# A Fourier neural operator with a token stack: order of the moving data in the transform along h, and buffers of the pixel MLP

## Chip, cores and metric

One core of a Trainium2 chip. The metric is the device time of one execution in microseconds (us); lower is better. TensorE (PE in the profile; PEld are its weight loads), VectorE (DVE), ScalarE (ACT), GpSimd (POOL) and the DMA queue of SyncE (SP) each run their own instruction stream and meet at semaphores. TensorE writes into eight PSUM banks of 512 float32 values a partition.

## What is computed

64 images of 64 x 64 pixels pass through a Fourier neural operator; its output, with text features, then passes through token stages (global attention, two mixtures of experts, head attention), which the change leaves alone. The operator, cut to what matters:

```python
h = layer_norm(x @ fc0_w + fc0_b, ln0_g, ln0_b)          # 64 images, 64 x 64, 32 channels
for i in range(4):
    x1 = spectral_conv(h, w1, w2)     # rfft2, 24 x 12 lowest modes times complex 32 x 32 weights, irfft2
    x2 = conv_w[i] @ h + conv_b[i]    # 32 x 32, per pixel
    h = layer_norm(x1 + x2)           # then gelu, except in the last layer
h = gelu(h @ fc1_w + fc1_b)           # 32 -> 128
h = gelu(h @ fc2_w + fc2_b)           # 128 -> 64
h = h @ fc3_w + fc3_b                 # 64 -> 1
```

## The kernel before

The operator works on an octet of 16 images at a time, four octets in all. A tile holds 4 images (4 x 32 channels on the 128 partitions), so an octet has 4 tiles of 4096 pixels each. All data is float32; the trace shows each float32 matmul as two passes, so two records of PE and two of PEld.

**A layer** (`layer_step`, run 16 times) goes through these steps on TensorE: `along_w` (L400 to L408) transforms along w; VectorE transposes the result from PSUM into `U` (`keep_u`, L688), so that h lies on the partitions, 64 rows for each of two tiles. `along_h` (L410 to L426) transforms along h: for each of two sides (pairs of tiles), two halves of the frequencies along w, and four images it issues four matmuls (real and imaginary table, two tiles on 64 rows each) of 192 columns, which are 32 channels x 6 frequencies. In memory a row of `U` has 32 adjacent channels for each value of k (frequency, real or imaginary), and successive values of k lie 64 elements apart; every second one is read. VectorE transposes each pair of images out of PSUM into `MB` (L702). In `along_h` the second side of a half uses banks that the transposes of the first have to free (`v_kept`); the first side uses banks of `U`'s second side (`u_kept`). Then come the mixing of the channels with the spectral weights (L464), which waits for 6 and then for 8 of the pairs of transposes, the inverse transforms (L479, L500), and the last one together with the 32 x 32 convolution (L514, L515), whose banks are normalised as they come: mean of squares by a matmul (L388), roots and squares on ScalarE (L576 to L582), products on VectorE (L639 to L648). The weights of the next layer are fetched by SP's queue when a mixing is over.

**The pixel MLP** (`mlp`, once an octet) makes 32 iterations of 4 x 512 pixels. TensorE in iteration i: fc1 of chunk i (L530, four matmuls on 32 rows each, into banks 0 to 3), fc2 of chunk i-1 (L540, four matmuls in two pairs, into banks 4 and 5), and in odd iterations from 3 on fc3 of two chunks (L550, into bank 6 or 7). ScalarE in iteration i: two GELUs of fc1's output, each over two banks and into half of `H1` (L609), and one GELU of fc2's output of chunk i-1 into one of two buffers `H2` (L615). `H1` has one buffer: the GELU of a pair waits until fc2 of the chunk before has read that pair. VectorE brings fc3's output out (L723) and, from iteration 8 on, splits the 32 pieces of the next octet's pixels into bfloat16 parts (five operations a piece, L667 and L669), 4 pieces in 3 iterations. The next octet starts when VectorE is through with both. The order of work on each engine is written out by hand; nothing is planned at run time. Storage is reused by hand as well: `SR` is 10 chunks of 512 elements (`SQ` its first five, `RS` its last five), which the normalisations use; of `YT0`, with 3072 elements a partition, the first 2048 hold pixels of the next octet during the MLP.

Of the kernel before, what the change touches and what calls it, by code (L numbers as in the profile page):

```python
# [26 lines left out]
CHUNK = 512  # L27
# [193 lines left out]
def operator(nc, din, hid, prm, tab, fc0c, fc1g, n_oct=N_OCT):  # L221
# [4 lines left out]
    with ExitStack() as ctx:  # L226
# [75 lines left out]
        HALF_KX = MODES // 2  # L302
        REPEAT = 2

        H1 = SQ[:, 0:4, :]
        H2 = [RS[:, 0:2, :], RS[:, 2:4, :]]


        BANKS = ((2, 3, 4, 7), (0, 1, 5, 6))
# [65 lines left out]
        def _(pe):  # L375
# [21 lines left out]
            def layer_step(it, n):  # L397
# [12 lines left out]
                def along_h(side, half):  # L410
                    for img in range(TILE_IMG):
                        if img % 2 == 0:
                            if side == 0:
                                pe.wait_ge(u_kept, it * 16 + 8 + 4 * half + img + 2)
                            else:
                                pe.wait_ge(v_kept, it * 8 + 2 * half + img // 2 + 1)
                            pe.sem_inc(passed, 1)
                        for ri in range(2):
                            for g in range(PAIR):
                                rows = slice(SIDE * g, SIDE * g + SIDE)  # L420
                                bank, at = BANKS[half][2 * (img // 2) + g], HALF_KY * CH * (img % 2)
                                k0 = 2 * HALF_KY * half + ri
                                frm = U[side][rows, img, :, k0:k0 + 2 * HALF_KY - 1:2]
                                mm = pe.matmul(PS[:, bank, at:at + HALF_KY * CH], t(f"fh{ri}")[rows, :], frm, start=(ri == 0), stop=(ri == 1))  # L424
                        if img % 2 == 1:
                            mm.then_inc(v_mm, 1)  # L426
# [93 lines left out]
            def mlp(octet):  # L520

                b, o = octet * NM, octet * NO
                for i in range(NM + 3):
                    if i < NM:
                        g, j = i // CHUNKS, i % CHUNKS
                        if i >= 1:
                            pe.wait_ge(fc1_act, 2 * (b + i))
                        for im in range(TILE_IMG):
                            rows = slice(CH * im, CH * im + CH)
                            mm = pe.matmul(PS[:, im, :], fc1g[rows, :], Z[rows, g, CHUNK * j:CHUNK * (j + 1)], start=True, stop=True)  # L530
                            if im % 2 == 1:
                                mm.then_inc(fc1_mm, 1)
                    if 1 <= i <= NM:
                        k = i - 1
                        if k >= 1:
                            pe.wait_ge(fc2_act, b + k)
                        for pair in range(2):
                            pe.wait_ge(fc1_act, 2 * (b + k) + pair + 1)
                            for s in range(2):
                                mm = pe.matmul(PS[64 * s:64 * s + 64, 4 + pair, :], q("fc2"), H1[:, 2 * pair + s, :], start=True, stop=True)  # L540
                            mm.then_inc(fc2_mm, 1)
                    if i >= 3 and i % 2 == 1:
                        m = (i - 3) // 2
                        pe.wait_ge(fc2_act, b + 2 * m + 2)
                        if m >= 2:
                            pe.wait_ge(fc3_kept, o + m - 1)
                        for odd in range(2):
                            for pair in range(2):
                                at = CH * (2 * odd + pair)
                                mm = pe.matmul(PS[at:at + CH, 6 + m % 2, :], q("fc3"), H2[odd][:, pair, :], start=True, stop=True)  # L550
                        mm.then_inc(fc3_mm, 1)
# [10 lines left out]
        @block.scalar  # L562
        def _(act):
            def norm(n, func):

                def finish(k):
                    act.wait_ge(norm_done, n * NCH + JN * (k + 1))
                    act.activation(half_of(ZT, k), half_of(ZT, k), func, bias=vecs[:, 2:3], scale=vecs[:, 1:2]).then_inc(z_done, 1)

                act.wait_ge(vecs_ready, n + 1)  # L570
                for c in range(NCH + LAG):
                    if c < NCH:
                        act.wait_ge(y_done, n * NCH + c + 1)
                        if c >= YB:
                            act.wait_ge(norm_done, n * NCH + c - YB + 1)
                        act.activation(SQ[:, c % YB, :], PS[:, c % YB, :], ACT.Square, bias=vecs[:, 0:1]).then_inc(sq_done, 1)  # L576
                    if c >= LAG:
                        v = c - LAG
                        act.wait_ge(var_done, n * NCH + v + 1)
                        act.activation(RS[:, v % YB, :], PS[:, YB + v % VB, :], ACT.Abs_reciprocal_sqrt, bias=epsb[:, 0:1]).then_inc(root_done, 1)  # L580
                        act.wait_ge(root_done, n * NCH + v + 1)
                        act.activation(SQ[:, v % YB, :], RS[:, v % YB, :], ACT.Square, bias=epsb[:, 1:2], scale=0.5 ** 0.5).then_inc(half_square_done, 1)  # L582
                    for k in range(HALVES):
                        if FINISH_AT[k] == c and func is not None:
                            finish(k)

            def layer_step(it, n, func):
                for part in range(2):
                    act.wait_ge(mix_mm, it * 2 + part + 2)
                    keep_mix(act.copy, part, 0)  # L590
                    keep_mix(act.copy, part, 2).then_inc(mix_kept, 1)
                act.wait_ge(y_turned, it * 4 + 2)
                for unit in T_ON_ACT:
                    act.wait_ge(t_mm, it * 8 + unit + 1)
                    keep_t(act.copy, unit).then_inc(t_kept, 1)
                for u in range(1, 16, 2):
                    act.wait_ge(tt_mm, it * 16 + u + 1)
                    act.copy(TT[0:HBLK * KRI, u // 4, 4 * (u % 4):4 * (u % 4) + 4, :], PS[0:HBLK * KRI, TT_BANKS[u], :].rearrange("p (a n) -> p a n", a=4)).then_inc(tt_kept_odd, 1)
                norm(n, func)

            def mlp(octet):
                b, o = octet * NM, octet * NO
                for i in range(NM + 1):
                    if i < NM:
                        for pair in range(2):
                            act.wait_ge(fc1_mm, 2 * (b + i) + pair + 1)
                            if i >= 1:
                                act.wait_ge(fc2_mm, 2 * (b + i - 1) + pair + 1)
                            act.activation(H1[:, 2 * pair:2 * pair + 2, :], PS[:, 2 * pair:2 * pair + 2, :], ACT.Gelu, bias=q("fc1b")).then_inc(fc1_act, 1)  # L609
                    if i >= 1:  # L610
                        k = i - 1
                        act.wait_ge(fc2_mm, 2 * (b + k) + 2)
                        if k >= 2:
                            act.wait_ge(fc3_mm, o + k // 2)
                        act.activation(H2[k % 2], PS[:, 4:6, :], ACT.Gelu, bias=q("fc2b")).then_inc(fc2_act, 1)  # L615

            act.wait_ge(prepared, 1)
            with act.Fori(0, n_oct) as octet:
                norm(octet * NORMS, ACT.Identity)
                with act.Fori(0, LAYERS - 1) as layer:  # L620
                    layer_step(octet * LAYERS + layer, octet * NORMS + 1 + layer, ACT.Gelu)
                layer_step(octet * LAYERS + LAYERS - 1, octet * NORMS + LAYERS, None)
                mlp(octet)

        @block.vector
        def _(dve):
# [63 lines left out]
            def layer_step(it, n, layer, last):  # L690
# [4 lines left out]
                for side in range(SIDES):  # L695
                    for half in range(2):
                        for pair in range(TILE_IMG // 2):
                            dve.wait_ge(v_mm, it * 8 + 4 * side + 2 * half + pair + 1)
                            for g in range(PAIR):
                                frm = PS[:, BANKS[half][2 * pair + g], 0:2 * HALF_KY * CH].rearrange("p (b c k) -> p b k c", b=2, c=CH)  # L700
                                b0 = TILE_IMG * (PAIR * side + g) + 2 * pair
                                kept = dve.transpose(MB[:, HALF_KY * half:HALF_KY * (half + 1), b0:b0 + 2, :].rearrange("p k b x -> p b k x"), frm)  # L702
                            kept.then_inc(v_kept, 1)
# [1115 lines left out]
```

## Time and profile before

| what | value |
|---|---|
| three executions | 6276.37, 6293.59, 6297.55 us; median 6293.59 |
| the profiled execution, its own time | 6281.86 us |
| its span in the trace | 6280.1 us |
| TensorE busy | 5188.4 us (83%), 48958 instructions |
| TensorE weight loads | 3082.8 us (49%) |
| ScalarE busy | 3491.3 us (56%) |
| VectorE busy | 3442.5 us (55%) |
| GpSimd busy | 136.6 us (2%) |
| mean granted TensorE clock | 0.93 of full |
| transform along h, first of 16 | 220.15 to 241.44 us |
| pixel MLP, first of 4 | 929.97 to 1080.0 us |
| end of the last pixel MLP | about 3975 us |

The profiled execution's own time is 1.8 us above its span (start and end of the program lie around it) and 0.2% below the median. The trace names each group of instructions by line and engine; "out<-in" are names of tiles in the program, so `U` and `MB`, which are views of `ZW`, appear as ZW, and `H1` and `H2` as SR.

### The profile page before, as it was taken

Reading aid. Unit: us, or ns where it says so; the run is one execution under the profiler, and the core shown is the slowest. Engines: PE = TensorE matmul, PEld = TensorE weight load, DVE = VectorE, ACT = ScalarE, POOL = GpSimd, SP = SyncE. Lnnn points to the kernel's source line nnn. Section 1 sums busy time; section 2 is a strip of 40 time slices with the busy share of each in tenths; the row PEclk is TensorE's granted clock in tenths of the full one; section 3 lists DMA queues with packets and bytes.
Section 4 is the critical chain, followed back from the end, with each engine's and each line's share of the span. In section 5 each row is a group of like instructions: output and inputs, shape, how many; then the busy total and the mean of one; then the engine's idle time right before and its main releaser. Section 6 shows DMA issues by size and latency. Waiting matters only on the chain. (4 is left out here: it accounts for less than half of the span.)

```text
span 6280.1 us, 120647 instructions
## 1 busy us (share of the span) xinstructions
PE 5188.4 (83%) x48958; PEld 3082.8 (49%) x48958; DVE 3442.5 (55%) x4681; ACT 3491.3 (56%) x5936; POOL 136.6 (2%) x21
## 2 busy tenths in 40 slices
PE   1888897788997789997689988499999995678576
PEld 0576671466772367773277773133333332256222
DVE  7666756777666776666866666500000003576655
ACT  2555657456646566446665547466666664345343
POOL 0000000100000000000000000000000000000000
PEclk9999999899999899999899999799999998899799
DMA  2000010000001100001000001100000000030000
GB/s 98 31 31 1 31 52 36 31 5 27 31 1 56 38 25 31 31 1 56 32 31 31 31 1 55 36 1 2 1 1 1 1 1 1 1 33 4 1 1 16
DMA packets 46368, 140.98 MB, mean 22 GB/s; under 512 B 38033, under 2 KB 40273, under 8 KB 41041
## 3 DMA queue, kind: packets, MB, share of 16 engines
q1 hardware_dynamic: 45840, 133.08, 6.0%
q8 instruction: 437, 7.16, 0.5%
q14 instruction: 91, 0.74, 0.0%
HBM read 127.36 MB, written 6.98 MB: 21 GB/s over the span
## 5 line engine op out<-in xcount | busy, mean ns | idle before, releaser
L1083 ACT ACTIVATE E<-att_ps 128x512 f32<-128x512 f32 x1278 | 750.3, 593 | 376.6 <-PE att_ps L1034 376.4
L514 PE MATMUL PS<-Z,conv_now 128*128 128x128 f32 x4096 | 805.3, 278 | 12.3 <-DVE Z L639 12.3
L515 PE MATMUL PS<-tab,ZW 96*128 96x128 f32 x4096 | 804.0, 278 | 0.0
L388 PE MATMUL PS<-SR,tab 128*128 128x512 f32 x1280 | 703.6, 636 | 118.9 <-ACT SR L576 89.9
L514 PEld LDWEIGHTS PS<-Z,conv_now 128*128 128x128 f32 x4096 | 667.0, 194 | 253.0 <-issue 218.4
L1034 PE MATMUL att_ps<-queries,XP 64*64 64x512 f32 x5112 | 723.6, 597 | 34.5 <-issue 32.2
L1046 PE MATMUL att_ps<-E,XB 64*64 64x512 f32 x5112 | 720.6, 605 | 18.7 <-ACT E L1083 11.7
L639 DVE SCALAR_TENSOR_TENSOR Z<-PS,vecs_now,SR 128x512 f32<-128x512 f32 x640 | 478.5, 748 | 412.7 <-ACT SR L580 412.7
L515 PEld LDWEIGHTS PS<-tab,ZW 96*128 96x128 f32 x4096 | 632.9, 194 | 0.0
L576 ACT ACTIVATE SR<-PS,vecs_now 128x512 f32<-128x512 f32 x640 | 435.7, 682 | 215.7 <-PE PS L515 192.0
L1098 DVE COPY sums_feature<-att_ps 128x512 f32<-128x512 f32 x18 | 12.4, 691 | 937.3 <-PE att_ps L1046 937.3
L324 ACT COPY ZW<-PS 128x384 f32<-128x384 f32 x64 | 53.8, 983 | 828.6 <-PE PS L464 828.6
L580 ACT ACTIVATE SR<-PS,epsb 128x512 f32<-128x512 f32 x640 | 437.2, 683 | 79.4 <-PE PS L388 79.0
L582 ACT ACTIVATE SR<-SR,epsb 128x512 f32<-128x512 f32 x640 | 462.1, 722 | 20.8
L648 DVE SCALAR_TENSOR_TENSOR Z<-SR,Z 128x512 f32<-128x512 f32 x640 | 454.9, 713 | 0.0
L642 DVE SCALAR_TENSOR_TENSOR SR<-PS,SR 128x512 f32<-128x512 f32 x640 | 440.7, 689 | 1.3
L1034 PEld LDWEIGHTS att_ps<-queries,XP 64*64 64x64 f32 x5112 | 249.9, 134 | 343.4 <-issue 329.8
L1046 PEld LDWEIGHTS att_ps<-E,XB 64*64 64x64 f32 x5112 | 174.9, 132 | 444.0 <-issue 439.9
L406 PE MATMUL PS<-ZW,tab 32*32 32x512 f32 x4096 | 217.3, 886 | 198.5 <-DVE ZW L634 133.6
L609 ACT ACTIVATE SR<-PS,prm 128x1024 f32<-128x1024 f32 x256 | 271.2, 1110 | 190.9 <-PE PS L540 175.5
L424 PE MATMUL PS<-ZW,tab 64*128 64x192 f32 x2048 | 341.2, 504 | 0.0
L388 PEld LDWEIGHTS PS<-SR,tab 128*128 128x128 f32 x1280 | 210.1, 201 | 192.4 <-ACT SR L576 165.1
(248 smaller groups left out, 7291.2 us busy)
## 6 DMA issues: line engine op xcount, KB each, us to landing
WS<-in_spec SPq DMA_DIRECT2D x16, 4608.0 KB, 14.6
ZW<-in_pix SPq DMA_DIRECT2D x20, 2048.0 KB, 14.9
tpr<-in_tokprm SPq DMA_DIRECT2D x1, 2939.0 KB, 9.5
att<-XP SPq DMA_DIRECT2D x9, 256.0 KB, 4.0
mha_v<-att SPq DMA_DIRECT2D x8, 288.0 KB, 9.1
result<-H SPq DMA_DIRECT2D x1, 2240.0 KB, 12.0
hid<-in_txt SPq DMA_DIRECT2D x4, 308.0 KB, 3.9
hid<-Z SPq DMA_DIRECT2D x64, 16.0 KB
```

Of the source, the lines that this page charges most:

```text
L388: pe.matmul(PS[:, YB + v % VB, :], t("mean"), SQ[:, v % YB, :], start=True, stop=True).then_inc(var_done, 1)
L514: pe.matmul(block, conv[:, :], pixels(ZT, c)[:, HBLK * k:HBLK * k + HBLK, :], start=True, stop=False)
L515: mm = pe.matmul(block, TT[0:HBLK * KRI, g, 4 * j + k, :], table, start=False, stop=True)
L576: act.activation(SQ[:, c % YB, :], PS[:, c % YB, :], ACT.Square, bias=vecs[:, 0:1]).then_inc(sq_done, 1)
L580: act.activation(RS[:, v % YB, :], PS[:, YB + v % VB, :], ACT.Abs_reciprocal_sqrt, bias=epsb[:, 0:1]).then_inc(root_done, 1)
L582: act.activation(SQ[:, v % YB, :], RS[:, v % YB, :], ACT.Square, bias=epsb[:, 1:2], scale=0.5 ** 0.5).then_inc(half_square_done, 1)
L639: dve.scalar_tensor_tensor(out=pixels(ZT, c), in0=of_bank(PS[:, c % YB, :]), scalar=vecs[:, 0:1], in1=of_bank(RS[:, c % YB, :]), op0=ALU.a ...
L642: dve.scalar_tensor_tensor(out=SQ[:, c % YB, :], in0=PS[:, YB + c % VB, :], scalar=LN_EPS, in1=SQ[:, c % YB, :], op0=ALU.add, op1=ALU.mult ...
L648: dve.scalar_tensor_tensor(out=z, in0=of_bank(SQ[:, v % YB, :]), scalar=1.5, in1=z, op0=ALU.subtract, op1=ALU.mult).then_inc(norm_done, 1)
L1034: mm = pe.matmul(ps[H2 * side:H2 * side + H2, j % 4, :], XF[r:r + H2, at:at + H2], Q[r:r + H2, half, :], start=True, stop=True)
L1046: mm = pe.matmul(ps[to:to + H2, 4 + 2 * half + r, :], X[rows, j, :], E[rows, j % 4, :], start=(p == 0), stop=(j >= NJ - 2))
L1083: act.activation(E[:, j % 4, :], ps[:, j % 4, :], ACT.Exp, accum_out=SUM[:, j, bass.ds(n, 1)]).then_inc(weighed, 1)
```

## The change

It has three parts. In `along_h` the 192 columns of each matmul are read with the frequencies outside and the channels inside; the result in PSUM has that order too, and VectorE's transposes (L702) read it accordingly. In the MLP `H1` has two buffers, so the GELU of chunk i waits for fc2 of chunk i-2; they lie in `SR`, and `H2` moves into the rest of `SR` and the free last third of `YT0`. And TensorE's fc1 of chunk i waits for the first GELU of chunk i-1 before its first two matmuls, for the second before the other two, where it waited for both before all four.

```diff
@@ -302,8 +302,8 @@
-        H1 = SQ[:, 0:4, :]
-        H2 = [RS[:, 0:2, :], RS[:, 2:4, :]]
+        H1 = [SR[:, 0:4, :], SR[:, 4:8, :]]
+        H2 = [SR[:, 8:10, :], YT0[:, :, :, :].rearrange("p y b x -> p (y b x)")[:, 2048:3072].rearrange("p (a n) -> p a n", n=CHUNK)]
@@ -420,7 +420,7 @@
                                 k0 = 2 * HALF_KY * half + ri
-                                frm = U[side][rows, img, :, k0:k0 + 2 * HALF_KY - 1:2]
+                                frm = U[side][rows, img, :, k0:k0 + 2 * HALF_KY - 1:2].rearrange("p c k -> p k c")
                                 mm = pe.matmul(PS[:, bank, at:at + HALF_KY * CH], t(f"fh{ri}")[rows, :], frm, start=(ri == 0), stop=(ri == 1))
@@ -523,9 +523,9 @@
-                        if i >= 1:
-                            pe.wait_ge(fc1_act, 2 * (b + i))
                         for im in range(TILE_IMG):
+                            if i >= 1 and im % 2 == 0:
+                                pe.wait_ge(fc1_act, 2 * (b + i) - 1 + im // 2)
                             rows = slice(CH * im, CH * im + CH)
@@ -537,7 +537,7 @@
-                                mm = pe.matmul(PS[64 * s:64 * s + 64, 4 + pair, :], q("fc2"), H1[:, 2 * pair + s, :], start=True, stop=True)
+                                mm = pe.matmul(PS[64 * s:64 * s + 64, 4 + pair, :], q("fc2"), H1[k % 2][:, 2 * pair + s, :], start=True, stop=True)
@@ -604,9 +604,9 @@
                             act.wait_ge(fc1_mm, 2 * (b + i) + pair + 1)
-                            if i >= 1:
-                                act.wait_ge(fc2_mm, 2 * (b + i - 1) + pair + 1)
-                            act.activation(H1[:, 2 * pair:2 * pair + 2, :], PS[:, 2 * pair:2 * pair + 2, :], ACT.Gelu, bias=q("fc1b")).then_inc(fc1_act, 1)
+                            if i >= 2:
+                                act.wait_ge(fc2_mm, 2 * (b + i - 2) + pair + 1)
+                            act.activation(H1[i % 2][:, 2 * pair:2 * pair + 2, :], PS[:, 2 * pair:2 * pair + 2, :], ACT.Gelu, bias=q("fc1b")).then_inc(fc1_act, 1)
@@ -697,7 +697,7 @@
-                                frm = PS[:, BANKS[half][2 * pair + g], 0:2 * HALF_KY * CH].rearrange("p (b c k) -> p b k c", b=2, c=CH)
+                                frm = PS[:, BANKS[half][2 * pair + g], 0:2 * HALF_KY * CH].rearrange("p (b k c) -> p b k c", b=2, c=CH)
```


## Rows read from the trace of the kernel before

**Rows 1.** The page: span, and busy time of each engine over it.
```profile
span 6280.1 us, 120647 instructions
...
PE 5188.4 (83%) x48958; PEld 3082.8 (49%) x48958; DVE 3442.5 (55%) x4681; ACT 3491.3 (56%) x5936; POOL 136.6 (2%) x21
```

**Rows 2.** The page's costliest groups: busy us, mean ns, idle time before, releaser.
```profile
L514 PE MATMUL PS<-Z,conv_now 128*128 128x128 f32 x4096 | 805.3, 278 | 12.3 <-DVE Z L639 12.3
L515 PE MATMUL PS<-tab,ZW 96*128 96x128 f32 x4096 | 804.0, 278 | 0.0
L388 PE MATMUL PS<-SR,tab 128*128 128x512 f32 x1280 | 703.6, 636 | 118.9 <-ACT SR L576 89.9
...
L609 ACT ACTIVATE SR<-PS,prm 128x1024 f32<-128x1024 f32 x256 | 271.2, 1110 | 190.9 <-PE PS L540 175.5
```

**Rows 3.** Busy time by stage; columns: start:end, length, five engines, clock, DMA.
```profile
220.15:241.40 21.25, 21.25 (x133) 13.70 (x128) 10.87 (x18) 0.00 (x0) 0.00 (x0) 0.97 0.00 1
...
929.97:1080.00 150.03, 115.38 (x640) 29.14 (x640) 95.77 (x176) 100.03 (x96) 0.00 (x0) 0.97 0.10 40
967.45:1074.71 107.26, 84.03 (x480) 21.08 (x472) 92.84 (x173) 75.52 (x73) 0.00 (x0) 1.00 0.01 3
```

**Rows 4.** Timeline of the first transform along h: start, length, engine, line.
```profile
220.15 21.36 PE L424 MATMUL PS<-ZW,tab 64*128 64x192 f32 x128
220.34 3.74 DVE L688 STREAM_TRANSPOSE ZW<-PS 128x512 f32<-128x512 f32 x4 [0.91 <-PE PS L406]
...
238.94 1.05 DVE L702 STREAM_TRANSPOSE ZW<-PS 128x384 f32<-128x384 f32 x2 [1.58 <-PE PS L424]
...
241.44 0.33 PE L464 MATMUL PS<-ZW,WS 128*64 128x64 f32 x2
```

**Rows 5.** Single lines: duration in ns min/median/max, first and last start.
```profile
L424 PE MATMUL PS<-ZW,tab x2048: 500/502/686, 220.2 to 3689.6; 64*128 64x192 f32 x187
...
L514 PE MATMUL PS<-Z,conv_now x4096: 271/275/582, 283.8 to 3816.3; 128*128 128x128 f32 x196
...
L540 PE MATMUL PS<-SR,prm x1024: 592/592/1115, 936.3 to 3970.9; 128*64 128x512 f32 x171
...
L406 PE MATMUL PS<-ZW,tab x4096: 584/1052/1059, 195.2 to 3667.9; 32*32 32x512 f32 x196
...
L464 PE MATMUL PS<-ZW,WS x4608: 293/312/338, 241.4 to 3709.5; 128*64 128x64 f32 x192
```

**Rows 6.** Timeline of the MLP in the first octet, columns as in rows 4.
```profile
993.73 0.31 PEld L530 LDWEIGHTS PS<-Z,fc_gained 32*128 32x128 f32 x8 [1.33 <-ACT SR L609]
...
995.99 2.12 ACT L609 ACTIVATE SR<-PS,prm 128x1024 f32<-128x1024 f32 x2 [1.31 <-PE PS L540]
...
998.00 1.11 ACT L615 ACTIVATE SR<-PS,prm 128x1024 f32<-128x1024 f32 x1
...
998.16 1.14 PE L530 MATMUL PS<-Z,fc_gained 32*128 32x512 f32 x8 [1.42 <-ACT SR L609]
...
999.24 1.94 PE L540 MATMUL PS<-SR,prm 128*64 128x512 f32 x8
...
1000.42 2.12 ACT L609 ACTIVATE SR<-PS,prm 128x1024 f32<-128x1024 f32 x2 [1.31 <-PE PS L540]
...
1001.11 1.06 PE L550 MATMUL PS<-SR,prm 128*32 128x512 f32 x8
```

**Rows 7.** Timeline of the end of that MLP.
```profile
1074.89 1.94 PE L540 MATMUL PS<-SR,prm 128*64 128x512 f32 x8 [1.50 <-ACT SR L615]
...
1076.87 1.11 ACT L615 ACTIVATE SR<-PS,prm 128x1024 f32<-128x1024 f32 x1 [2.11 <-PE PS L540]
```

**Rows 8.** The same timeline: fc3 in iteration 9, VectorE's last pieces and output.
```profile
974.51 1.07 PE L550 MATMUL PS<-SR,prm 128*32 128x512 f32 x8
...
1065.51 0.42 DVE L667 CAST ZW<-ZW 128x512 bf16<-128x512 f32 x1
...
1073.96 0.75 DVE L723 TENSOR_SCALAR Z<-PS,prm 128x512 f32<-128x512 f32 x1
```

## The prediction

> **What bounds the kernel now.** I read the page's head and groups first, then the durations of single lines, then the timeline of the two stages that the change touches, then the busy time of those stages. TensorE is busy for 83% of the span [rows 1], but a share over everything decides nothing. Two stages matter; both are gone by about 3980 us, and the token stages behind them are not touched.
>
> The first is the transform along h. It runs 16 times (4 octets, 4 layers), and each run is one unbroken stream of TensorE: 64 matmuls of 192 columns, recorded as two passes each, from 220.15 until the mixing matmuls start at 241.44, 21.3 us [rows 4]. VectorE, which turns each pair of images, is busy for only 10.9 us of it [rows 3] and waits for TensorE. So TensorE's time per matmul is the stage's time. 128 records in 21.36 us, two at a time (there are two groups of 64 rows), is a slot of 21.0/64 = 0.328 us for two records.
>
> The second is the pixel MLP, 32 iterations in each of 4 octets, 150.0 us an octet [rows 3]. In it ScalarE is busy for 100.0 and VectorE for 95.8, TensorE for 115.4: none is full, so the period is a chain. The GELU of fc1 starts at 995.99 and again at 1000.42: 4.43 us an iteration [rows 6]. The chain is fc2's first pair, GELU of fc1 (two pieces, 1.0 us apart), GELU of fc2, fc2 again. fc1's GELU may not overwrite its single buffer before fc2 has read it: ScalarE is idle for 190.9 us ahead of L609 over the four octets [rows 2].
>
> **Part A: moving data with the channels inside.** Now 6 frequencies, 512 bytes apart, are the innermost elements of what TensorE reads; after, 32 adjacent channels are. What does the trace say of such reads? Matmuls on contiguous data at the full clock last 592 ns for 512 columns (L540) and 275 ns for 128 (L514, which reads runs of 32 adjacent elements, as the new form does) [rows 5]. That is 317 ns for 384 columns, 0.826 ns a column, and a fixed tail of 169 ns. 192 columns should take 328 ns in all and 0.160 of slot. L424 takes 502, so 0.333 of slot, 1.73 ns a column [rows 5]. L464, whose innermost elements lie 256 bytes apart, takes 312 for 64 columns, 2.2 ns a column. L406 reads runs of 16 adjacent channels in sixteen tiles at once and reaches 584 for 512 columns where the clock is full; its median of 1052 leaves 883 beside 415 without the tail, the lower clock level [rows 5]. So it is the distance between elements that doubles L424, not the row groups and not the length of a run.
>
> The stage's gain: 64 x (0.328 - 0.160) = 10.75 us. Three things take from it. (1) The clock: the granted clock was 0.97 in the first such stage [rows 3], some 1.3 us at 1.2 GHz, where 192 columns take 0.32 on contiguous data too; 4 slots don't gain, 0.65 us, and in other stages less: 0.4. (2) The fourth pair of images must wait for the last transpose of U, which ends at 220.34 + 3.74 = 224.08, 3.9 us after the start [rows 4]; TensorE gets there after 3 x 8 x 0.160 = 3.9 us, so 0.2 is lost. (3) VectorE's 16 transposes, 0.525 us each as they are now [rows 4], can start at 224.08 only, and end 8.4 later, 12.4 after the stage's start. The mixing needs the sixth of eight pairs (12 transposes, 3.9 + 6.3 = 10.3 us) and TensorE itself is free at about 10.8: a near tie, costing nothing. The second half of the mixing waits for all eight, and comes 8.8 us later. Their source is now contiguous too; I cost this at nothing, since what hides the transposes is TensorE's 10.8 us. Were they as slow as L688's 3.74/4 = 0.94 us [rows 4], the twelfth would end at 15.2 and the gain would be 6 us instead of 10; were they free, it would still be 10.2. Net 10.15 x 16 = **162 us**. Bounds for the size: 0 and 172.
>
> **Part B: two buffers for fc1's output.** It removes the wait of GELU(i) for fc2(i-1); it adds no instruction. What is late next? fc2's output still has one pair of banks, so fc2(i) waits for fc2's GELU(i-1), and that GELU waits for fc2(i). This chain stands in the trace at the end of the stage, where no fc1 is left: fc2 starts at 1074.89, its GELU at 1076.87, 1.98 us [rows 7]; add the GELU's 1.11 and the 0.13 from its end (998.00 + 1.11) to fc2 at 999.24 [rows 6]: 3.22 us. In every second iteration the GELU also waits for fc3, since fc3 reads the buffer that it writes: 1.87 from fc2's start to fc3's (999.24 to 1001.11), 1.06 of fc3, some 0.05, 1.11 and 0.13 [rows 6]: 4.22. Two iterations take 7.44 where they took 8.86. ScalarE's three GELUs need 3.0 each iteration, TensorE's streaming the same, both below. That would be 16 x 1.42 = 22.7 us an octet.
>
> But VectorE has work of its own here: from iteration 8 on it splits the next octet's 32 pieces of pixels. Three pieces take 1073.96 - 1065.51 = 8.45 us, 2.82 each [rows 8]. After the output of fc3 in iteration 9, 30 pieces and 12 outputs of at most 0.75 follow: 84.6 + 9.0 = 93.6 us. That fc3 starts at 974.51 [rows 8] and comes about 5.5 us sooner; it ends at 970.1, its output at 970.9, VectorE at 1064.5, against 1080.0 now. TensorE and ScalarE would be done by 1058. TensorE has two banks for fc3, so the lag (up to 7 us) never reaches it, but the next octet waits for VectorE. Gain 15.5 to 16.5 an octet, 16 x 4 = **64 us**. Bounds: 0 and 4 x 22.7 = 91.
>
> **Part C: fc1's banks released by pairs.** It gains where TensorE is idle between the two GELUs. By then it is still in fc2 (1.87 us from the GELU's end, while the second GELU ends 2.0 after it), so nothing: 0 to 0.1 an iteration, hidden by VectorE's splits anyway. The moved H2 changes addresses only.
>
> **Sum.** 162 + 64 = 226 us off the profiled execution's 6281.9: 6056. That execution lies 0.2% below the median of 6293.6, by which it would be 6068. I say 6060. Two versions of this kernel can be told apart by about 0.3%, 19 us.
>
> **Rivals.**
> *Weight loads serialise.* Every matmul loads 128 columns of weights anew. Streaming 128 columns takes 275 - 169 = 106 ns [rows 5]. If a load held its path as long, and the two loads of a slot went one after the other, a slot would need 0.213: gain 64 x 0.115 = 7.4 us a stage, 118 in all, and 6282 - 118 - 64 = 6100. Against: eight loads into four row groups pass in 0.31 us [rows 6], less than half of 8 x 0.106. Chance 8%. The Trainium skill (TensorE: Matmul & The Clock Gate, section "Back-to-back issue gap") says that in a stream of loads and matmuls the spacing is set by both. The same page's "LDWEIGHTS (loading the stationary operand)" puts a load at its columns over 1.2 GHz, 107 ns here; laid end to end, its loads give 6100, side by side 6056.
>
> *The distance isn't the cause*, but two streams of 64 rows share something: part A gives nothing, 6218. L406 at 584 speaks against it [rows 5]. 4%.
>
> *Part B gives nothing*: the chain through fc2's single pair of banks or VectorE costs more than I read. 6282 - 162 = 6120. For it: all three engines are loaded to two thirds. 6%.
>
> *Slower: TensorE's clock.* The place is the normalisations behind the transform, where TensorE streams through L514, L515 and L388. If the shorter stage with its waits for VectorE's transposes left the clock at 1.2 GHz, those lines (805 + 804 + 704 us) would cost up to their own time again [rows 2]; it turns the result once about 245 us more of that work, 11%, runs at half. That gives over 6300. Against: the clock was 1.00 through a stretch in which TensorE was busy 84.0 of 107.3 us [rows 3], and in the transform it will be idle for less. 3%.
>
> **How the numbers follow.** Forecast 79%, the others 8, 4, 6 and 3. The range from 6025 (172 and 82 off) to 6125 holds the forecast with its bounds and the rivals at 6100 and 6120, about 85%; left out are 6218, slower, and tails. All but the clock's rival and 1% of accidents are faster by more than 0.3%.
>
> **What would show it.** Right: L424's median near 330 ns instead of 502, the stage 10.8 to 11.3 us long, VectorE's gaps between its transposes gone; in the MLP, GELUs of fc1 alternating at about 3.2 and 4.2 us, VectorE without a wait from iteration 10 on, the stage at 134 us, its end set by VectorE. Wrong: L424 at 430 to 500; a stage over 12 us, with TensorE waiting for transposes; the MLP at 4.43 an iteration; a granted clock under 0.9 in the layers.

## Result and profile after

| | before | after |
|---|---|---|
| median of the runs | 6295.6 us (4 runs) | 6057.7 us (4 runs) |
| lowest and highest | 6276.4 to 6308.7 | 6055.2 to 6061.1 |
| the profiled execution | 6281.9 | 6055.2 |

The ratio after/before is 0.9625, with a 95% interval of 0.9599 to 0.9651: 3.75% faster. Between the two profiled executions the difference is 226.7 us, between the medians 237.9.

The page of the changed kernel: the span, and the busy time of each engine, against [rows 1].

```profile
span 6053.4 us, 120639 instructions
...
PE 5046.5 (83%) x48958; PEld 3048.0 (50%) x48958; DVE 3433.3 (57%) x4681; ACT 3497.3 (58%) x5936; POOL 136.7 (2%) x21
```

Not an instruction of PE has gone; it is busy for 142 us less, at the same 83% of a shorter span. The first transform along h, on the timeline (start, length, engine, line), against [rows 4]:

```profile
220.28 11.00 PE L424 MATMUL PS<-ZW,tab 64*128 64x192 f32 x128
220.57 3.79 DVE L688 STREAM_TRANSPOSE ZW<-PS 128x512 f32<-128x512 f32 x4 [0.90 <-PE PS L406]
224.23 5.62 DVE L702 STREAM_TRANSPOSE ZW<-PS 128x384 f32<-128x384 f32 x12
...
230.01 1.05 DVE L702 STREAM_TRANSPOSE ZW<-PS 128x384 f32<-128x384 f32 x2 [0.16 <-PE PS L424]
```

The same 128 records pass in 11.0 us instead of 21.4. VectorE begins its transposes when those of `U` are done and runs through twelve of them without a gap; before, it waited 1.58 us ahead of nearly every pair. From the first matmul to the first of the mixing the 16 stages take 10.99 us on average where they took 21.25. The view of the single line (ns min/median/max), against [rows 5]:

```profile
L424 PE MATMUL PS<-ZW,tab x2048: 322/323/686, 220.3 to 3477.1; 64*128 64x192 f32 x187
```

502 has become 323. The pixel MLP, PE and ScalarE, against [rows 6]:

```profile
916.08 2.12 ACT L609 ACTIVATE SR<-PS,prm 128x1024 f32<-128x1024 f32 x2
...
918.27 1.11 ACT L615 ACTIVATE YT<-PS,prm 128x1024 f32<-128x1024 f32 x1
919.33 2.12 ACT L609 ACTIVATE SR<-PS,prm 128x1024 f32<-128x1024 f32 x2
...
922.51 1.11 ACT L615 ACTIVATE SR<-PS,prm 128x1024 f32<-128x1024 f32 x1 [1.06 <-PE PS L550]
...
923.55 2.12 ACT L609 ACTIVATE SR<-PS,prm 128x1024 f32<-128x1024 f32 x2
```

fc1's GELUs start at 916.08, 919.33 and 923.55: 3.25 and 4.22 us apart, 7.47 for two iterations instead of 8.86. ScalarE no longer waits for fc2 (L540) ahead of L609; its one gap, 1.06 us in every second iteration, is the wait for fc3 (L550). The end of the stage, against [rows 7, 8]:

```profile
1021.39 0.42 DVE L667 CAST ZW<-ZW 32x512 bf16<-32x512 f32 x1
1021.85 1.41 DVE L723 TENSOR_SCALAR Z<-PS,prm 128x512 f32<-128x512 f32 x2
1021.87 0.13 PEld L394 LDWEIGHTS PS<-ZW,fc_parts 128*128 128x128 bf16 x2 [5.12 <-DVE ZW L667]
1021.87 1.46 PE L394 MATMUL PS<-ZW,fc_parts 128*128 128x512 bf16 x3 [4.21 <-DVE ZW L667]
```

PE ends fc3 4.2 us before VectorE has split the last piece of pixels, and the next octet's first matmul (L394) waits for that. Two outputs of fc3 are then brought out back to back, the first long ready. The stage as a whole and its part behind iteration 9, with the columns of [rows 3]:

```profile
890.65:1023.26 132.61, 119.09 (x643) 31.28 (x643) 95.70 (x176) 101.54 (x96) 0.00 (x0) 0.95 0.11 46
926.80:1023.26 96.46, 85.45 (x477) 22.16 (x475) 90.11 (x167) 74.05 (x71) 0.00 (x0) 0.98 0.01 4
```

132.6 us against 150.0; in the second stretch VectorE is busy for 90.1 of 96.5 us, with its waits on its own semaphores between.

**Where the 226.7 us came from.** The transform: 16 x 10.26 = 164.2. The MLP from its first matmul to the next octet's first instruction on VectorE: 134.1, 133.8 and 134.1 us against 152.5, 153.4 and 152.7, and in the last octet 137.0 against 153.7 to the start of the token stages: 73 in all. That is 237. The mixing gave back 8 (19.21 us on average against 18.69, told below), and the token stages, which the change doesn't touch, took 4.9 us more in this execution (2306.5 against 2301.6; in the traces of the experiments up to number 9, 2299 to 2313). Other small differences make up the rest.

### The profile page after: what moved, and what is told of

The parts are those of the page before. It is cut to its first block and busy times, and to the rows that moved or that the text cites. A ratio compares the mean times of both kernels' runs of the same rounds, so it can differ in the third digit from the quotient of the medians.

```text
span 6053.4 us, 120639 instructions
## 1 busy us (share of the span) xinstructions
PE 5046.5 (83%) x48958; PEld 3048.0 (50%) x48958; DVE 3433.3 (57%) x4681; ACT 3497.3 (58%) x5936; POOL 136.7 (2%) x21
## 5 line engine op out<-in xcount | busy, mean ns | idle before, releaser
L514 PE MATMUL PS<-Z,conv_now 128*128 128x128 f32 x4096 | 804.2, 278 | 12.6 <-DVE Z L639 12.6
L514 PEld LDWEIGHTS PS<-Z,conv_now 128*128 128x128 f32 x4096 | 665.4, 194 | 250.7 <-issue 214.9
L464 PE MATMUL PS<-ZW,WS 128*64 128x64 f32 x4608 | 307.4, 316 | 0.0
L464 PEld LDWEIGHTS PS<-ZW,WS 128*64 128x64 f32 x4608 | 302.9, 160 | 3.6 <-issue 3.6
```

The lines of the kernel that those rows point to most:

```text
L464: mm = pe.matmul(result, WS[:, MODES * ky + kx, :], images, start=True, stop=True)
L514: pe.matmul(block, conv[:, :], pixels(ZT, c)[:, HBLK * k:HBLK * k + HBLK, :], start=True, stop=False)
```

## Experiments

The theory: TensorE's read of elements that lie far apart runs at half rate, the transform is worth 164 us and the MLP some 70; the release by pairs is worth nothing; the MLP's pace is the chain through fc2 and fc3, and its end VectorE's splitting.

**1. The order alone.** The kernel before with the two lines on the order (of `along_h` and of L702) as after. 

> Only the transform along h reads and writes channels inside; the MLP is as before. Theory (the distance between elements doubles TensorE's read): L424 at 323 ns as after the whole change, stage 11.0 us instead of 21.25, 16 x 10.26 = 164 us less than before. Rival (the gain needs the MLP's change too, or part of it is given back elsewhere): less than 150 or more than 178.

6129.4 us against 6293.6 before, ratio 0.9748 (0.9727 to 0.9768): 164.2 us less. L424 has 323 ns, the stage 11.05 us. The order's gain stands alone.

**2. The MLP alone.** The kernel after, with those two lines as before. 

> Only the MLP's two parts; the transform along h is as before. Theory: 17 us an octet, 67 us less than before in all, with fc1's GELUs 3.2 and 4.2 us apart and VectorE busy to the end of the stage. Rival (MLP and transform share a bound, such as the clock): under 55 or over 80.

6213.9 us, ratio 0.9879 (0.9856 to 0.9901): 80 us less by the medians, with 62 to 91 in the interval, so the total neither confirms 67 nor excludes it, and 80 is also where the rival begins. The stage itself is clearer: from the MLP's first matmul to the next octet 134.3 us against 152.5, as after the whole change, and over the four octets it is 73 us less, where 67 was expected. The parts add up: 164 + 80 = 244 beside 238, within what the runs scatter. No bound that the two parts share shows.

**3. No release by pairs.**

```diff
-                        for im in range(TILE_IMG):
-                            if i >= 1 and im % 2 == 0:
-                                pe.wait_ge(fc1_act, 2 * (b + i) - 1 + im // 2)
+                        if i >= 1:
+                            pe.wait_ge(fc1_act, 2 * (b + i))
+                        for im in range(TILE_IMG):
```

> The whole change without the release by pairs of banks: fc1 of a chunk waits for both GELUs of the one before. Theory: 0 to 0.1 us an iteration on TensorE, hidden by VectorE's pixel splits; time as after the change within 5 us, two iterations still 7.4 to 7.5 us. Rival (the release by pairs carries a share of the gain): over 10 us more than after the change, two iterations at 7.8 or more.

6052.0 us, against 6057.7 with it, which is within the noise. The timeline of ScalarE:

```profile
920.71 2.12 ACT L609 ACTIVATE SR<-PS,prm 128x1024 f32<-128x1024 f32 x2
922.90 1.11 ACT L615 ACTIVATE YT<-PS,prm 128x1024 f32<-128x1024 f32 x1
924.06 2.12 ACT L609 ACTIVATE SR<-PS,prm 128x1024 f32<-128x1024 f32 x2
927.14 1.11 ACT L615 ACTIVATE SR<-PS,prm 128x1024 f32<-128x1024 f32 x1 [0.96 <-PE PS L550]
928.18 2.12 ACT L609 ACTIVATE SR<-PS,prm 128x1024 f32<-128x1024 f32 x2
```

fc1's GELUs start 3.35 and 4.12 us apart: the same 7.47 for two. The 0.10 us that the release saves in one iteration goes into the wait for fc3 in the next (1.06 us instead of 0.96). The third part of the change is worth nothing here.

**4. Results 24 bytes apart in PSUM.** After, but with the old order in PSUM on both sides of it.

```diff
-                                mm = pe.matmul(PS[:, bank, at:at + HALF_KY * CH], t(f"fh{ri}")[rows, :], frm, start=(ri == 0), stop=(ri == 1))
+                                mm = pe.matmul(PS[:, bank, at:at + HALF_KY * CH].rearrange("p (c k) -> p k c", c=CH), t(f"fh{ri}")[rows, :], frm, start=(ri == 0), stop=(ri == 1))
...
-                                frm = PS[:, BANKS[half][2 * pair + g], 0:2 * HALF_KY * CH].rearrange("p (b k c) -> p b k c", b=2, c=CH)
+                                frm = PS[:, BANKS[half][2 * pair + g], 0:2 * HALF_KY * CH].rearrange("p (b c k) -> p b k c", b=2, c=CH)
```

> TensorE reads channels inside as after the change, but writes each matmul's 192 results into PSUM in the old order, 6 elements (24 bytes) apart, and VectorE reads them in the old order. Theory (only the read of SBUF counts): L424 stays at 323 ns, L702 at 540, stage 11 us. Rival (the Trainium skill, SBUF - State Buffer, states PSUM lines of 8 bytes and that non-contiguous patterns there slow matmuls much; then part of the 502 ns was the write's): L424 between 400 and 502 ns.

The one execution took 6060.0 us. The two single lines:

```profile
L424 PE MATMUL PS<-ZW,tab x2048: 322/323/686, 220.4 to 3474.1; 64*128 64x192 f32 x187
...
L702 DVE STREAM_TRANSPOSE ZW<-PS x256: 523/541/587, 224.2 to 3474.9; 128x384 f32<-128x384 f32 x128
```

Neither TensorE's write into PSUM nor VectorE's read of it minds the step of six elements. The rival in the expectation, that such a pattern slows the matmul much, is not borne out for this one: 323 ns with either order, and the measurement decides. The whole of the 179 ns was the read of SBUF.

**5 and 6. How near is near enough?** The 32 channels in a different order, with a step of 2 or of 4 elements between neighbours in the stream. What follows takes the channels as if they lay in their own order, so both kernels leave out the right pairing of channels and weights, and their results are not those of the operator; the amount of work is the same. The edit for a step of 2 (for 4, `b=4`):

```diff
-                                frm = U[side][rows, img, :, k0:k0 + 2 * HALF_KY - 1:2].rearrange("p c k -> p k c")
+                                frm = U[side][rows, img, :, k0:k0 + 2 * HALF_KY - 1:2].rearrange("p c k -> p k c").rearrange("p k (a b) -> p k b a", b=2)
```

> The order after the change, but the 32 channels are taken in two runs of 16 with 2 elements (8 bytes) between neighbours; the channels so arrive permuted in the rest of the layer. Rule of 16-byte lines (two elements of a line follow one another): L424 at 323 ns. Rival (any step other than 1 costs): 500 ns. Third possibility: in between, near 410.

> As the run with step 2, but with 4 elements (16 bytes) between neighbours, in four runs of 8; the channels arrive permuted. Rule of 16-byte lines (one element of a line at a time): L424 at 500 ns, the whole cost of the old order at a thirty-second of its distance. Rival (only distances of 64 bytes and more cost): 323 ns.

L424 with the step of 2, and then with the step of 4 elements:

```profile
L424 PE MATMUL PS<-ZW,tab x2048: 319/321/686, 220.8 to 3479.7; 64*128 64x192 f32 x187
```

```profile
L424 PE MATMUL PS<-ZW,tab x2048: 497/500/685, 220.8 to 3644.3; 64*128 64x192 f32 x187
```

321 against 500 ns, and 6052.9 against 6227.0 us for the kernel, one execution of each. Nothing changes between a step of 1 and of 2 elements, all of it between 8 and 16 bytes, and 512 bytes (502 ns) are no worse than 16. One thing changes along with the step: the channels come in runs of 16 elements with a step of 2, in runs of 8 with a step of 4. Experiment 10 keeps the runs of L464 at 16 elements and changes only the distance, 256 bytes or adjacent: 312 ns or 222. So distance alone is enough to slow the read; that no part of the 500 ns comes from shorter runs was not tried by itself.

The Trainium skill (SBUF — State Buffer, section "Specifications (TRN2)") describes lines of 16 bytes, each of which has to be hit at least twice for the full bandwidth. The trace agrees with that: with 8 bytes between neighbours two elements share a line, with 16 bytes none do, and for this float32 matmul that is 0.83 ns a column against 1.73.

**7. VectorE's splits sooner.** `SPLIT_AT` with 4 in place of 8. 

> The change, with VectorE's pixel splits from iteration 4 on instead of 8, 32 pieces over 28 iterations. Theory (VectorE sets the end of the MLP): the stage ends with fc3, 4 to 5 us an octet sooner, 16 to 20 us less than after the change; pairs of iterations stay at 7.46 us. Rival (VectorE only fills what TensorE leaves): within 5 us of after.

```diff
-        SPLIT_AT = lambda i: max(0, i - 8) * NCH // (NCH - 8)
+        SPLIT_AT = lambda i: max(0, i - 4) * NCH // (NCH - 4)
```

6040.6 us, 17 less than with the change alone. The first octet's stage, up to the next octet, takes 130.6 us instead of 134.1, and ScalarE's pace is the same 3.25 and 4.22. VectorE set the end of the stage and not its pace.

**8. A third buffer for fc2's output, and the early splits.** The even chunks alternate between two buffers, one of them in the storage of the spectral weights, which is free during the MLP. The splits are early as in experiment 7.

```diff
-        H2 = [SR[:, 8:10, :], YT0[:, :, :, :].rearrange("p y b x -> p (y b x)")[:, 2048:3072].rearrange("p (a n) -> p a n", n=CHUNK)]
+        more = WS[:, 0:16, :].rearrange("p m n -> p (m n)").rearrange("p (a n) -> p a n", n=CHUNK)
+        odd_h2 = YT0[:, :, :, :].rearrange("p y b x -> p (y b x)")[:, 2048:3072].rearrange("p (a n) -> p a n", n=CHUNK)
+        H2 = [SR[:, 8:10, :], odd_h2, more, odd_h2]
...
-                                mm = pe.matmul(PS[at:at + CH, 6 + m % 2, :], q("fc3"), H2[odd][:, pair, :], start=True, stop=True)
+                                mm = pe.matmul(PS[at:at + CH, 6 + m % 2, :], q("fc3"), H2[(2 * m + odd) % 4][:, pair, :], start=True, stop=True)
...
-                        if k >= 2:
-                            act.wait_ge(fc3_mm, o + k // 2)
-                        act.activation(H2[k % 2], PS[:, 4:6, :], ACT.Gelu, bias=q("fc2b")).then_inc(fc2_act, 1)
+                        if k >= 3:
+                            act.wait_ge(fc3_mm, o + (k // 2 if k % 2 else k // 2 - 1))
+                        act.activation(H2[k % 4], PS[:, 4:6, :], ACT.Gelu, bias=q("fc2b")).then_inc(fc2_act, 1)
```

> As the run with early splits, and the even chunks of fc2's output have two buffers, so that fc2's GELU no longer waits for fc3. Theory (fc3 is in the chain of every second iteration, and behind it TensorE's own order is next, as fc1 follows fc3): two iterations at 7.2 to 7.3 us instead of 7.46, 6 to 9 us an octet less than after, 25 to 36 in all. Rival (fc3's wait was the whole excess over ScalarE's 3.0): 6.5 us for two iterations, 14 an octet less.

6025.0 us, 33 less than with the change alone, ratio to before 0.9584 (0.9567 to 0.9600). ScalarE's timeline (fc1's GELU is L611 here, fc2's L617, the fc1 matmul L532):

```profile
922.05 2.13 ACT L611 ACTIVATE SR<-PS,prm 128x1024 f32<-128x1024 f32 x2
...
926.34 2.12 ACT L611 ACTIVATE SR<-PS,prm 128x1024 f32<-128x1024 f32 x2 [0.94 <-PE PS L532]
928.35 1.11 ACT L617 ACTIVATE YT<-PS,prm 128x1024 f32<-128x1024 f32 x1
929.35 2.13 ACT L611 ACTIVATE SR<-PS,prm 128x1024 f32<-128x1024 f32 x2
```

Two iterations take 929.35 - 922.05 = 7.30 us. The gap has moved from fc2's GELU to fc1's: L611 now waits for fc1 (L532), which stands behind fc3 in TensorE's own order. Taking one wait away lets the next one show, as expected: of the 1.06 us that ScalarE idled in two iterations 0.94 are still there, and two iterations are 0.17 us shorter.

**9. VectorE's splits later.** `SPLIT_AT` with 12. 

> The change, with VectorE's pixel splits from iteration 12 on, 32 pieces over 20 iterations. Theory (VectorE sets the end of the MLP): its work behind iteration 13 is 30 pieces and 10 or 11 outputs, so the stage ends about 12 us an octet later, 50 us more than after the change, although TensorE could do its part at the same pace. Rival (VectorE's splits merely follow): within 5 us of after, or no more than the 5 us an octet that they stick out now.

One execution took 6113.5 us, 56 more than with the change alone; the first octet's stage, up to the next octet, takes 147.1 us instead of 134.1. The single line of VectorE's outputs and those who waited for it (us in all, times):

```profile
L723 DVE TENSOR_SCALAR Z<-PS,prm x64: 741/751/752, 909.6 to 3794.7; 128x512 f32<-128x512 f32 x64
...
  PEld PS L550: 44.3, 20
  PE PS L550: 24.1, 12
```

Beside the later end, the lag here outgrows fc3's two banks: fc3's matmuls wait 24 us for outputs and its weight loads 44. With the change alone the loads wait 3.2 us in all, once an octet, and the matmuls not at all.

**10. The rule carried to the mixing.** On top of experiment 8, the mixing's input is stored with the 16 images adjacent. VectorE's transposes then write elements that lie 64 bytes and more apart, where they wrote adjacent ones.

```diff
-        MB = lane[:, 0:MODES * OCT, 32:64].rearrange("p (k b) x -> p k b x", b=OCT)
+        MB = lane[:, 0:MODES * OCT, 32:64].rearrange("p (k r) (q b) -> p k r q b", r=16, b=OCT)
...
-                                images = MB[:, ky, :, kx:kx + 17:16].rearrange("p b s -> p s b").unsqueeze(1).broadcast_to([P, REPEAT, 2, OCT])
+                                images = MB[:, ky, kx // 2:kx // 2 + 9:8, kx % 2, :].unsqueeze(1).broadcast_to([P, REPEAT, 2, OCT])
...
-                                frm = PS[:, BANKS[half][2 * pair + g], 0:2 * HALF_KY * CH].rearrange("p (b k c) -> p b k c", b=2, c=CH)
+                                frm = PS[:, BANKS[half][2 * pair + g], 0:2 * HALF_KY * CH].rearrange("p (b k r q) -> p b k r q", b=2, r=16, q=2)
-                                kept = dve.transpose(MB[:, HALF_KY * half:HALF_KY * (half + 1), b0:b0 + 2, :].rearrange("p k b x -> p b k x"), frm)
+                                kept = dve.transpose(MB[:, HALF_KY * half:HALF_KY * (half + 1), :, :, b0:b0 + 2].rearrange("p k r q b -> p b k r q"), frm)
```

> As the third buffer with early splits, and the rule of the read distance carried to the mixing: its input is kept with the 16 images adjacent, so that L464 reads runs of 16 instead of single elements 256 bytes apart, while VectorE's transposes write elements 64 bytes and more apart. Theory: L464 falls from 312 ns to 222 to 235 (169 of tail, 53 of streaming), the mixing from 17.6 us to 9 to 10; the transposes take 0.7 to 0.94 us instead of 0.54 and delay the mixing by 2 to 4 us; 4.5 to 7 us a layer, 70 to 110 us less than the run with the third buffer. Rival (loads or issue bound a matmul of 64 columns): L464's stream stays near 17 us, and the slower transposes make the kernel slower than the run with the third buffer.

5883.3 us, ratio to before 0.9351 (0.9335 to 0.9366), 142 less than experiment 8, where 70 to 110 was expected. The timeline of the first layer (L426 is the transform along h here, L704 VectorE's transposes, L466 the mixing):

```profile
220.52 11.32 PE L426 MATMUL PS<-ZW,tab 64*128 64x192 f32 x128
...
224.30 10.63 DVE L704 STREAM_TRANSPOSE ZW<-PS 128x384 f32<-128x384 f32 x16
...
232.31 8.62 PE L466 MATMUL PS<-ZW,WS 128*64 128x64 f32 x288 [0.46 <-issue]
```

and the durations of the mixing's matmuls and of the transposes:

```profile
L466 PE MATMUL PS<-ZW,WS x4608: 216/222/271, 232.3 to 3334.2; 128*64 128x64 f32 x192
...
L704 DVE STREAM_TRANSPOSE ZW<-PS x256: 772/795/894, 224.3 to 3326.5; 128x384 f32<-128x384 f32 x128
```

The mixing falls from 19.1 to 9.35 us on average, the transposes take 0.795 instead of 0.54 us and hold the mixing back by 0.84 us only: 16 x (9.75 - 0.84) = 142.6. The price of the delay was what I over-estimated: sixteen transposes pass in 10.63 us, 0.66 each, because back to back one begins before the last has ended, and adding up their durations misses that. And the 17.6 us from which I started was the shorter of two lengths that the mixing has (below).

## Why the prediction was right

The sum was 226 us off the profiled execution, and 226.7 was measured; the forecast of 6060 stands beside a median of 6057.7. The causes hold; the closeness of the number is partly luck, as the steps show.

**The read distance** was the right cause. 0.826 ns a column, taken from L540 and L514, gave 328 ns for L424 where 323 came. Experiment 1 shows that the order is enough by itself, 4 that PSUM has no share in it, 5 and 6 that it begins between a step of 8 and one of 16 bytes. The rival of a shared stream (6218) fell with 1. That of serial loads (6100) fell with the stage's length: 128 records in 11.00 us, two at a time, are (11.00 - 0.32) / 64 = 0.167 us a slot with the waits in it, near the 0.160 of the sum, where loads end to end wanted 0.213.

**What the transform loses** was taken as 0.6 us a stage, net 10.15; 10.26 was measured. The clock's part is there: the stages with a granted clock of 1.00 over them take 10.8 to 10.9 us, the longest, with 0.93, 11.4. VectorE holds nothing up, but the near tie that was worked out is none. The first twelve transposes pass in 5.62 us, 0.47 each where 0.525 was taken, and end 9.6 us after the stage's start; the mixing starts at 10.9, when TensorE is through. Experiment 10 shows the price once that cover is gone: with transposes of 0.795 us, the mixing waits for the twelfth.

**The MLP's chain** was 3.22 and 4.22 us by the sum, 3.25 and 4.22 by the trace. The wait for fc3 is shown: experiment 8 takes that link out and finds 7.30 for two. That fc2's pair of banks sets the short iteration is not: in it ScalarE works for 2.12 and 1.11 us (916.08 to 918.20, 918.27 to 919.38), so it idles for 0.07 us only. The prediction took ScalarE's three GELUs at 3.0 us, well below the chain; by these rows they need nearly as much as the chain, and no run tells the two apart.

**VectorE as the end of the MLP** was right (7 and 9), but the term was mis-sized: 16 us an octet forecast, 18.3 measured, 73 instead of 64 in all. The timeline says where. fc3 of iteration 9 comes 38.2 us after the stage's start instead of 44.5, so 6.3 sooner where I took 5.5; VectorE's rest took 92.6 us instead of 93.6; and from the last output to the next octet 1.5 us pass instead of 2.5, a term that the sum did not have, as TensorE already works on the next octet while the last two outputs are brought out.

**What the prediction left out:** in this execution the mixing cost 0.5 us a layer more, 8 us, and the token stages 4.9 us more, without any change to them. Together they cancel the 2 us by which the transform's term and the 9 us by which the MLP's term were too small. So the agreement to 1 us is partly luck; the terms are right to some 10 us.

**The release by pairs** was costed at nothing, and 3 shows it.

**The clock's rival** found no support. It named three lines of the normalisations; the page of the changed kernel has them as they were, 2309 us in all against 2313 in [rows 2]:

```profile
L514 PE MATMUL PS<-Z,conv_now 128*128 128x128 f32 x4096 | 804.2, 278 | 12.6 <-DVE Z L639 12.6
L388 PE MATMUL PS<-SR,tab 128*128 128x512 f32 x1280 | 702.0, 635 | 124.6 <-ACT SR L576 96.9
L515 PE MATMUL PS<-tab,ZW 96*128 96x128 f32 x4096 | 802.4, 277 | 0.0
```

The mean granted clock is 0.927 after and 0.932 before; I don't read that small difference as an effect.

## What to carry to other kernels

For a float32 matmul, look at the step between neighbouring elements of the moving operand (the one that is streamed, not the weights). In this kernel 8 bytes cost nothing and 16 bytes doubled its streaming time, and moving the long steps to the outer dimensions was free; where the layout has to pay for it in another engine's writes, as in experiment 10, a priced trade of 0.25 us more on a hidden transpose against half of the matmul stream was worth 142 us.

When a chain is shortened by a second buffer, work out the next chain and also the total of every engine that has a fixed amount of work in the stage: here the pace of every second iteration went to fc3, the end to VectorE, and moving VectorE's work four iterations forward was worth 17 us more. Two isolated lines with known column counts (here 512 and 128) give the rate and the tail from which a third one can be judged.

## What the runs showed that was not expected

The mixing (L464), whose code is the same, has two lengths within one execution. The timeline of the changed kernel, TensorE only, two of its 16 stages:

```profile
582.82 17.62 PE L464 MATMUL PS<-ZW,WS 128*64 128x64 f32 x288
```

```profile
1138.12 19.71 PE L464 MATMUL PS<-ZW,WS 128*64 128x64 f32 x288
```

Before the change 8 of 16 stages were of the longer kind, after it 12; in experiment 4 it was 8 again. Over the eleven traces in which the mixing's code is the same it is between 8 and 14, in no order that follows the edits, so the 8 us above are not shown to be an effect of the change. The granted clock is full in all of them. The mixing reads elements 256 bytes apart here; with adjacent images (experiment 10) the stages last 8.6 to 10.2 us. What puts a stage into the one or the other was not tried and stays open.

TensorE's write into PSUM with a step of 24 bytes cost nothing (323 ns both ways), nor did VectorE's read of it (541 against 540). VectorE's write to SBUF did cost: with neighbours 64 bytes and more apart instead of adjacent, its transposes of 384 elements went from 536 ns (experiment 8) to 795.
